# A graph-network kernel on one core: edge products in float32 instead of six bfloat16 part products, with 14-tile segments

### Which function is being tuned?

```python
h = jax.nn.relu(edge_attr @ w1 + b1)              # [E, 32]
w_e = (h @ w2 + b2).reshape(-1, HID, HID)         # one 32x32 matrix an edge
msg = jnp.einsum('eh,eho->eo', x[src], w_e)       # gather of x by source
agg = jax.ops.segment_sum(msg, dst, num_segments=N_NODES)
cnt = jax.ops.segment_sum(ones, dst, num_segments=N_NODES)
return agg / jnp.maximum(cnt, 1.0) + x @ root_w + root_b
```

### What does the change do?

Both factors of the edge product stay float32. The node table has 32 float32 words a row (128 bytes), `he` is one float32 array with its column of ones, and the splitting of both into parts is gone. Each tile and group takes one float32 matmul instead of six bfloat16 ones. The mask is the 0/1 output of the comparison itself (no multiplication by -1), and the masked rows are written by one float32 multiplication a tile instead of three bitwise ANDs for six tiles. A segment has 14 tiles (2 x 7), a chunk 56, a layer 28 chunks; there are 8 gather slots of 7 tiles and 4 slots of masked rows instead of 3. The mask buffer is kept for two segments, `mk` is laid out with the 33 sums of one unit side by side, so that ScalarE writes it contiguously and the contraction reads it with a stride of 33 words, and ScalarE copies it in one or two instructions a slot. The window of three groups ends at chunk 19 instead of 20. (The band stage keeps its ring of 3, under the name `BRING`; the other hunks are that renaming and the bias row of `w1`, moved from last to first.)

```diff
@@ -34,34 +34,34 @@
 BANDS = -(-GROUPS // BAND)
 
 
-SUB = 6
-SUBS = 3
+SUB = 7
+SUBS = 2
 SEG = SUB * SUBS
-SEGS = 3
+SEGS = 4
 CHUNK = SEG * SEGS
 CHUNKS = -(-N_EDGES // (P * CHUNK))
 TILES = CHUNKS * CHUNK
 TROWS = -(-TILES // P)
 TPAD = TROWS * P
-RING = 3
+BRING = 3
+RING = 4
 GRING = SEGS * SUBS
+XRING = 4
 HE_SEGS = CHUNKS * SEGS + 2
 
 
 
-WINDOWS = [(0, 11, 4), (11, 20, 3), (20, CHUNKS, 2)]
+WINDOWS = [(0, 11, 4), (11, 19, 3), (19, CHUNKS, 2)]
 NGMAX = 4
 WMAX = JN * NGMAX
 K1 = HID + 1
 PARTS = 3
-PW = HID // 2
-ROW_W = PARTS * PW
 FAR = 1 << 20
 LCM = 12
 
 
 
-PRODUCTS = [(0, 2), (0, 1), (0, 0), (1, 1), (1, 0), (2, 0)]
+BANK_UNITS = {4: 14, 3: 11, 2: 14}
 
 
 def groups_of_tile(t):
@@ -81,7 +81,7 @@
 def gnn_program(nc, x_rows, src_t, dst_t, ea_t, w1_b, w2_b, root_b, root_bias, lin_w, lin_bias,
                 lout_b, lout_bias, dec1_b, dec1_bias, dec2_b, dec2_bias, tile_ng, tile_valid,
                 tile_scale, out):
-    table = nc.dram_tensor("node_table", (GPAD * JN, ROW_W), U32, kind="Internal").ap()
+    table = nc.dram_tensor("node_table", (GPAD * JN, HID), F32, kind="Internal").ap()
     local_dram = nc.dram_tensor("local_of_edge", (P, TPAD), F32, kind="Internal").ap()
     table_rows = table.rearrange("(c p j) w -> p c (j w)", p=P, j=JN)
 
         idx = sb("idx", [P, RING, SEG], U32)
...
-
-        XM_W = PARTS * SUB * WMAX * PW
-        work = sb("work", [P, RING * XM_W])
-        xm = work[:, :].bitcast(U32).rearrange("p (s w) -> p s w", s=RING)
-        mk = sb("mk", [P, K1, CHUNK * NGMAX])
-        mk_flat = mk[:, :, :].rearrange("p k u -> p (k u)")
+        xg = sb("xg", [P, GRING, SUB, HID])
+        he = sb("he", [P, RING, SEG, K1])
+        mask = sb("mask", [P, 2, SEG, WMAX])
+
+
+        XM_W = SUB * WMAX * HID
+        work = sb("work", [P, XRING * XM_W])
+        xm = work[:, :].rearrange("p (s w) -> p s w", s=XRING)
+        mk = sb("mk", [P, CHUNK * NGMAX, K1])
+        mk_flat = mk[:, :, :].rearrange("p u k -> p (u k)")
 
         XW = ROWS * JN * NODE_F
...
+        he_ps = [ps[:, 4, 0:SEG * HID], ps[:, 7, 0:SEG * HID]]
+        contr = ps[:, 5, :]
...
@@ -173,15 +170,11 @@
         ea_in = [sem(f"ea_in{i}") for i in range(RING)]
         gathered = [sem(f"gathered{i}") for i in range(GRING)]
         slot_taken = sem("slot_taken")
-        mask_eq = sem("mask_eq")
         mask_set = sem("mask_set")
         xm_done = sem("xm_done")
         units_done = sem("units_done")
         he_mm = sem("he_mm")
         he_act = sem("he_act")
-        he_r1 = sem("he_r1")
-        he_mid = sem("he_mid")
-        he_split = sem("he_split")
         evac = sem("evac")
         contr_done = sem("contr_done")
         r_done = sem("r_done")
...
-            h_r = work[:, 0:16 * P].rearrange("p (q w) -> p q w", q=4)
-            tab = mk_flat[:, 0:ROWS * JN * ROW_W]
-            tab_b = tab.bitcast(BF16).rearrange("p (c j s h) -> p c j s h", c=ROWS, j=JN, s=PARTS)
+            tab = mk_flat[:, 0:ROWS * JN * HID].rearrange("p (c w) -> p c w", c=ROWS)
             quads = [(q * 4, min(4, ROWS - q * 4)) for q in range(-(-ROWS // 4))]
             with nc.Block() as block:
                 @block.sync
                 def _(sp):
                     for q, (c0, cn) in enumerate(quads):
-                        sp.wait_ge(s_dve, 2 * q + 3)
-                        sp.dma_start(table_rows[:, c0:c0 + cn, :],
-                                     tab.bitcast(U32).rearrange("p (c w) -> p c w", c=ROWS)[:, c0:c0 + cn, :]
-                                     ).then_inc(s_store, 16)
+                        if q % 2 == 0:
+                            sp.wait_ge(s_dve, q // 2 + 2)
+                        else:
+                            sp.wait_ge(s_act, q // 2 + 1)
+                        sp.dma_start(table_rows[:, c0:c0 + cn, :], tab[:, c0:c0 + cn, :]).then_inc(s_store, 16)
                     sp.wait_ge(s_store, 16 * len(quads))
 
                 @block.tensor
@@ -527,13 +519,10 @@
                 @block.scalar
                 def _(act):
                     for q, (c0, cn) in enumerate(quads):
-                        src = ps[:, q, 0:cn * P].rearrange("p (c j h) -> p c j h", c=cn, j=JN)
-                        act.wait_ge(s_pe, q + 1)
-                        nc.scalar.copy(tab_b[:, c0:c0 + cn, :, 0, :], src).then_inc(s_act, 1)
-
-                        act.wait_ge(s_dve, 2 * q + 2)
-                        rest = h_r[:, q, 0:cn * P].rearrange("p (c j h) -> p c j h", c=cn, j=JN)
-                        nc.scalar.copy(tab_b[:, c0:c0 + cn, :, 1, :], rest).then_inc(s_act, 1)
+                        if q % 2 == 1:
+                            act.wait_ge(s_pe, q + 1)
+                            nc.scalar.copy(tab[:, c0:c0 + cn, :],
+                                           ps[:, q, 0:cn * P].rearrange("p (c w) -> p c w", c=cn)).then_inc(s_act, 1)
 
                 @block.gpsimd
                 def _(pool):
@@ -543,14 +532,11 @@
                 def _(dve):
                     nc.vector.tensor_copy(g0[:, :], g0_first[:, :]).then_inc(s_dve, 1)
                     for q, (c0, cn) in enumerate(quads):
-                        src = ps[:, q, 0:cn * P].rearrange("p (c j h) -> p c j h", c=cn, j=JN)
-                        rest = h_r[:, q, 0:cn * P].rearrange("p (c j h) -> p c j h", c=cn, j=JN)
-                        dve.wait_ge(s_act, 2 * q + 1)
-                        nc.vector.tensor_tensor(rest, src, tab_b[:, c0:c0 + cn, :, 0, :],
-                                                ALU.subtract).then_inc(s_dve, 1)
-                        dve.wait_ge(s_act, 2 * q + 2)
-                        nc.vector.tensor_tensor(tab_b[:, c0:c0 + cn, :, 2, :], rest,
-                                                tab_b[:, c0:c0 + cn, :, 1, :], ALU.subtract).then_inc(s_dve, 1)
+                        if q % 2 == 0:
...
                     @block.sync
                     def _(sp):
...
                                 sp.wait_ge(he_mm, i * SEGS + (s + 1))
-                                sp.dma_start(ea[0:SUB * EDGE_F, (s + 2) % RING, :, :].rearrange("p a e -> p (a e)"),
+                                sp.dma_start(ea[1:1 + SUB * EDGE_F, (s + 2) % RING, :, :].rearrange("p a e -> p (a e)"),
...
@@ -588,13 +575,10 @@
                         with pool.Fori(0, CHUNKS) as i:
                             for s in range(SEGS):
 
-                                if s:
-                                    pool.wait_ge(idx_in[s], i * 16 + 16)
-                                else:
-                                    pool.wait_ge(idx_in[s], i * 16)
+                                pool.wait_ge(idx_in[s], i * 16 + 16)
                                 for q in range(SUBS):
 
-                                    pool.wait_ge(xm_done, i * (SEGS * SUBS) + (s * SUBS + q + 1))
+                                    pool.wait_ge(xm_done, i * GRING + (s * SUBS + q + 1))
 
                                     nc.gpsimd.sem_inc(slot_taken, 1)
                                     for t in range(SUB):
@@ -604,136 +588,94 @@
                                                 ap=idx[:, s, q * SUB + t:q * SUB + t + 1], axis=0),
                                         ).then_inc(gathered[s * SUBS + q], 16)
 
-                        pool.wait_ge(idx_in[0], CHUNKS * 16)
+                        pool.wait_ge(idx_in[0], CHUNKS * 16 + 16)
                         for n in range(GRING):
                             pool.wait_ge(gathered[n], CHUNKS * SUB * 16)
 
 
-                    def he_rest(slot):
-                        nc.vector.tensor_tensor(he_r[:, :, :], he32[:, slot, :, :], hp[:, slot, 0, :, 0:HID],
-                                                ALU.subtract).then_inc(he_r1, 1)
-
-                    def he_middle(slot):
-                        nc.vector.tensor_copy(hp[:, slot, 1, :, 0:HID], he_r[:, :, :]).then_inc(he_mid, 1)
-
-                    def he_low(slot):
-                        nc.vector.tensor_tensor(hp[:, slot, 2, :, 0:HID], he_r[:, :, :],
-                                                hp[:, slot, 1, :, 0:HID], ALU.subtract).then_inc(he_split, 1)
-
                     @block.vector
                     def _(dve):
-                        nc.vector.sem_inc(xm_done, SEGS * SUBS)
-
-                        dve.wait_ge(he_act, 1)
-                        he_rest(0)
-                        dve.wait_ge(he_r1, 1)
-                        he_middle(0)
-                        dve.wait_ge(he_mid, 1)
-                        he_low(0)
+                        nc.vector.sem_inc(xm_done, GRING)
+
                         for first, end, ng in WINDOWS:
                             w = JN * ng
                             with dve.Fori(first, end) as i:
                                 for s in range(SEGS):
 
                                     nc.vector.tensor_tensor(
-                                        eq[:, :, 0:w],
+                                        mask[:, s % 2, :, 0:w],
```

(153 more changed lines are left out.)

49 lines of the change are left out of this document (24 added, 25 removed).

### What does the profiler show before the change?

How to read it: one execution, slowest core, us unless ns; L and a number is a source line. 1 busy time by engine, 2 the same in 40 slices (tenths; PEclk the granted TensorE clock), 3 DMA queues, 4 the chain that set the end, 5 groups by cost and what they waited for, 6 DMA issues and landing times. The chain is left out here.

```text
span 6955.8 us, 211275 instructions
## 1 busy us (share of the span) xinstructions
PE 4039.9 (58%) x94692; PEld 3831.8 (55%) x94692; DVE 3898.4 (56%) x3998; ACT 1722.0 (25%) x2121; POOL 5205.2 (75%) x4713
## 2 busy tenths in 40 slices
PE   3666666565544466666656544446666666654445
PEld 2666666565444466666656544446666665554444
DVE  6666665565444466666555544446666665554444
ACT  2222222222111222222222212122222222221112
POOL 3887887777777487878777777747778777777774
PEclk6777777776666677777777666567777777775666
DMA  2111111111111111111111111111111111111111
GB/s 57 25 24 24 25 24 27 28 28 28 24 24 24 42 24 24 25 24 24 28 27 29 27 25 24 24 42 25 24 24 24 25 27 28 27 27 25 24 25 38
DMA packets 228220, 190.95 MB, mean 27 GB/s; under 512 B 118915, under 2 KB 225958, under 8 KB 226726
## 3 DMA queue, kind: packets, MB, share of 16 engines
q0 software_dynamic: 150336, 115.76, 12.5%
q1 hardware_dynamic: 77158, 63.37, 3.2%
HBM read 172.40 MB, written 6.39 MB: 26 GB/s over the span
## 5 line engine op out<-in xcount | busy, mean ns | idle before, releaser
L601 POOL DMA_INDIRECT xg<-node_table,idx x4698 | 5181.6, 1103 | 1468.7 <-issue 1466.8
L652 DVE TENSOR_TENSOR work<-xg,mask 128x1536 uint32<-128x1536 uint32 (+2 forms) x2349 | 3118.9, 1382 | 2871.4 <-DMA xg<-node_table,idx 2822.3
L713 PE MATMUL ps<-hp,work 128*128 128x33 bf16 x86508 | 2521.0, 187 | 2497.3 <-DVE work L652 2381.6
L713 PEld LDWEIGHTS ps<-hp,work 128*128 128x128 bf16 x86508 | 2439.1, 103 | 2623.3 <-issue 2609.3
L757 ACT COPY mk<-ps 128x792 f32<-128x792 f32 (+2 forms) x783 | 1278.5, 1633 | 3738.9 <-PE ps L713 3714.3
L725 PE MATMUL ps<-mk,w 128*128 128x216 f32 (+2 forms) x5742 | 1018.9, 347 | 156.5 <-ACT mk L757 156.5
L725 PEld LDWEIGHTS ps<-mk,w 128*128 128x128 f32 x5742 | 988.9, 221 | 173.6 <-issue 165.6
L676 PE MATMUL ps<-w,ea 97*128 97x192 f32 x1602 | 418.1, 409 | 132.0 <-ACT msg_t L763 48.4
L676 PEld LDWEIGHTS ps<-w,ea 97*128 97x128 f32 x1602 | 331.1, 238 | 157.7 <-ACT msg_t L763 66.6
L763 ACT COPY msg_t<-ps 128x216 f32 (+2 forms) x87 | 25.8, 297 | 1040.7 <-PE ps L725 1040.7
L731 ACT ACTIVATE he<-ps 128x576 f32<-128x576 f32 x267 | 183.8, 688 | 262.5 <-PE ps L676 262.4
(11 more groups left out here) (107 smaller groups left out, 405.2 us busy)
## 6 DMA issues: line engine op xcount, KB each, us to landing
xg<-node_table,idx POOLq DMA_INDIRECT x4698
ea<-ea_t SPq DMA_DIRECT2D x267, 144.0 KB
w<-w_b SPq DMA_DIRECT2D x3, 2112.0 KB, 12.2
idx<-src_t SPq DMA_DIRECT2D x262, 9.0 KB, 3.9
node_table<-mk SPq DMA_DIRECT2D x9, 384.0 KB, 2.6
work<-x_rows SPq DMA_DIRECT2D x2, 1664.0 KB, 7.2
local<-local_of_edge SPq DMA_DIRECT2D x4, 832.0 KB, 4.8
out_rows<-mk SPq DMA_DIRECT2D x1, 1664.0 KB, 5.4
```

The costliest lines, as they stand in the source:

```text
L601: nc.gpsimd.indirect_dma_start(out=xg[:, s * SUBS + q, t, :], out_offset=None, in_=table, in_offset=bass.IndirectOffsetOnAxis(ap=idx[:, s, ...
L652: last = nc.vector.tensor_tensor(xm[:, q, a * SUB * w * PW:(a + 1) * SUB * w * PW].rearrange("p (t w c) -> p t w c", t=SUB, w=w), xg[:, s ...
L713: last = nc.tensor.matmul(ps[:, 2 * q + t // 3, u * K1:(u + 1) * K1], xb[:, a, t * ng + g, :], hp[:, s, b, q * SUB + t, :], start=n == 0, ...
```

### How long did it take before?

| quantity | value |
|---|---|
| time, median of 3 runs | 7001.66 us (6994.33 to 7019.8) |
| span of the profiled execution | 6955.8 us |
| GpSimd busy | 5205.2 us (75%) |
| TensorE matmuls busy / weight loads busy | 4039.9 us (58%) / 3831.8 us (55%) |
| VectorE busy | 3898.4 us (56%) |
| ScalarE busy | 1722.0 us (25%) |
| software-issued DMA (the gathers) | 150336 packets, 115.76 MB |

### Faster or slower?

Run time went up by 20.8%.

The changed kernel takes 8462.17 us (8456.38 to 8471.57, 4 runs) against 7002.86 us before: a ratio of 1.2077, 95% interval 1.2057 to 1.2096. It is slower by 1459 us. The page of the changed kernel: first the busy times, then the TensorE clock in 40 slices, then the costliest groups.

A forecast was written before the change was run, and what follows sets the result against it. GpSimd's gathers were taken to bound the edge stages. From 7002 us, minus 172 (gather loss), plus 8 (six more gathers), minus 15 (unsplit node table, quicker start and drain) gave about 6820 us; predicted 6815 us, range 6710 to 6920.

The forecast's parts named there:

- What bounded the kernel, and what the change does there: Edge stages: GpSimd's 4698 gathers set the time, busy 5181.6 us; TensorE and VectorE do not limit.
- The failed step: Edge products on TensorE: the six bfloat16 products come off an engine with time to spare; no cost given for float32 ones.
- the copies into `mk`: Edge stages: the smaller copies come off engines that have time to spare; no separate size given.
- The loss of the gathers: GpSimd gathers beside VectorE mask products: loss proportional to mask time, falling from 765 to 593 us, 172 us less.
- The strongest case for slower: Gathers: loss goes by number of mask instructions, 4704 short ones cost 1532 us, time about 7750 us; chance of slower 0.06.

### Why was the prediction wrong?

**What bounded the kernel, and what the change does there: right for before, wrong for after.** The prediction said that the gathers of GpSimd set the end, that TensorE and VectorE had time to spare, and that the product change came off an engine that does not matter. For the kernel before this holds. The failed step is the next one: it took the six bfloat16 products off TensorE and put the float32 product in their place at no cost, so that TensorE could not become the bound. Measured, these products went from 2521.0 to 5865.8 us, and TensorE became the bound. The page of before already had a warning: it counts 5742 float32 records for 2871 contraction matmuls, two for each, at 1018.9 / 5742 = 177 ns on average.

**The main cause of the 1459 us is the float32 products on TensorE: each is two records (entries of the trace), each record loads its own 128 columns of weights, and nine in ten records run at half clock.** Each product has 128 columns of weights (the masked rows) and streams only 33 columns. In bfloat16 a record took 3.39 us / 128 = 26 ns at a granted clock of 1.00, six of them 0.16 us; even at 0.50 it was 2.17 / 70 = 31 ns. In float32 a product is two records of 103 ns each at 1.00 and 214 ns each at 0.50: 0.21 or 0.43 us. The sum over the kernel went from 2521.0 to 5865.8 us, and TensorE from 58% to 97% busy. With six bfloat16 matmuls put back for each product (on two operands, the low parts left out), all else of the change kept, the kernel took 6372.11 us (ratio to before 0.9137). With float32 kept but half as many matmuls, of 66 columns each (every second unit's own weights left out), it took 6368.38 us, and a record cost 114 or 223 ns: the columns are not what costs, but the record with its load. The load itself is the likely part, as a bfloat16 record with as many weights and columns costs 26 ns, but no run had float32 records with fewer weights. Against these two kernels, which the gathers bound, TensorE as the new bound costs about 2090 us; some 600 us of that are hidden in the result, because the gathers got faster.

**What a weight load costs by type.** The Trainium skill's page "TensorE: Matmul & The Clock Gate", section "LDWEIGHTS (loading the stationary operand)", gives a load's time as its columns divided by 1.2, in ns, an estimate of 107 ns for 128 columns. For float32 the trace agrees at the granted clock of 1.00, with 103 to 114 ns a record; at 0.50 a record took 214 to 223 ns, and there the measurement decides. The Trainium skill's section "Weight-path perf modes — Fast Weight Load (FWL) and DoubleRow" says that the fast load is on for 128 weights whose type is not FP32; by that rule bfloat16 weights load fast and float32 ones do not, and the trace agrees, with 26 ns a record in bfloat16 beside 103 ns in float32.

**The clock made it worse.** In the stretch of the changed kernel that was read (730 to 803 us) the granted clock is 0.50 in the first 4 us of a contraction, 1.00 in its other 22 us and in the first 3.5 us of products behind it, and 0.50 in the rest of the products, though TensorE has no idle time there (23.70 of 23.70 us busy). At 0.50 the float32 records double from 103 to 214 ns, while the bfloat16 ones go from 26 to 31 ns. As an estimate from the rows, all products at 1.00 would be 28896 x 0.103 = 2976 us instead of 5865.8, and TensorE would be busy for about 5280 us instead of 8172.0, less than the 6054 us that the gathers and the gaps between them take in the kernel with six bfloat16 matmuls (4595.8 + 1457.9). By this estimate it takes both, float32 records and half clock, to make the kernel slower. No run held the clock at 1.00 with these products, so how much of the whole loss the clock makes is not measured by a run.

**A second cause, of about 560 to 590 us, is the new layout of `mk`, also unpriced.** The prediction counted the copies into `mk` but not the contraction that reads it, every 33rd word. With that layout alone undone the changed kernel took 7871.01 us instead of 8462.17, and a contraction record 196 ns instead of 406, at a granted clock of 1.00; at 0.50 the two differ little, 0.36 against about 0.4 us. Once the products are short this costs nothing (6366.74 us with both undone, 6372.11 us with the products alone), for TensorE is then off the path. The Trainium skill, "SBUF — State Buffer", section "Door 1: The DMA port swizzle (why `[64,N]` ≈ `[32,N]`)", tells of lines of 16 bytes and of a price for each access that goes to another line; by that rule a stride of 132 bytes pays at every element, and the trace agrees, with 406 against 196 ns at 1.00.

**The loss of the gathers: mechanism half right, size wrong.** The prediction read that mask products of VectorE stretch the gathers from 0.94 us, put this at 765 us over the kernel, and took it as proportional to VectorE's mask time, so 593 us would remain and 172 us be gained. Measured in the changed kernel: 4588.4 - 4704 x 0.94 = 167 us remain, so 600 us were gained. So the number was off on this side too: with TensorE off the path the kernel took 6366.74 us, some 340 us below the forecast's lower end of 6710. The loss goes by the length of a single VectorE instruction. With the ANDs of the kernel before merely cut from 1.382 us to 0.565 us each, and VectorE 12% longer at them, the mean gather fell from 1.103 to 0.994 us and the kernel took 6438.61 us (ratio 0.9239). With one mask instruction of 3.0 us on average for each seven tiles, in the kernel with both TensorE edits (bfloat16 products and the old layout of `mk`), it took 7534.84 instead of 6366.74 us. The strongest case for slower that the prediction named, a loss that goes by the number of mask instructions, is refuted by the same runs. The slowdown that came had another source than the one named.

**How a mask product holds a gather.** The Trainium skill, "SBUF — State Buffer", section "Who interferes with whom", says that a VectorE instruction with two SBUF inputs contends with a GpSimd instruction that reads SBUF, and that the one that comes second is blocked until the first has finished. A mask product has two SBUF inputs, and the gather's indices lie in SBUF; if a gather counts as an instruction that reads them there, it waits by that rule for the rest of one VectorE instruction, whatever their number. The trace agrees: a gather that met an instruction of 3.89 us took 4.61 us, and beside seven instructions of 0.63 us in a row one gather took 1.40 us and the next 0.94 us.

### What carries over to other kernels?

Price a matmul of few columns by its weight loads, in its type: a float32 matmul here is two records, and with 128 weight columns and 33 moving ones it cost 0.21 to 0.43 us, against 0.16 to 0.19 us for six bfloat16 ones; if float32 is wanted, let one load serve more moving columns, since twice the columns cost only 4 to 11% more. Read the counts of a profile line against the program's, since they tell how many passes an instruction is. Where GpSimd's gathers set the pace, keep each VectorE instruction beside them short: cutting the three mask instructions of a slot into nine, in the kernel before, gave 7.6%.

### What did the runs show of the hardware that was not expected?

- TensorE busy without a gap can be held at half clock: 0.50 over 23.70 us of float32 products of 33 columns, and 1.00 over 10.00 us of the contraction of 224 columns. The Trainium skill, "TensorE: Matmul & The Clock Gate", section "What's actually happening", says that activity releases the throttle; the trace shows that being busy in the profile did not do so here, and the measurement decides.
- Twice the moving columns are nearly free in float32: 66 instead of 33 columns took 114 instead of 103 ns at 1.00, and 223 instead of 214 ns at 0.50.
- A moving float32 operand read with a stride of 33 words takes twice the time of a contiguous one: 406 against 196 ns for a record of 224 columns at 1.00. At 0.50 it hardly shows, with about 0.4 against 0.36 us.
- Cutting each mask instruction of VectorE into three, from 1.382 to 0.565 us on average, made the kernel faster by 7.6% although VectorE's mask time rose from 3118.9 to 3487.4 us.
